# Attention and spectral mixing on eight cores: a new strip order, early loads, mixing with stationary weights, and a last pass in fp32 on two row tiles

## The diff under test

Strips are taken in another order: the other half of the image first, the own half last, and the last four strips of the sum stay in SBUF (`xs`) for the last pass. Constants, the first two transposed strips, two of eight groups of mixing weights, the constants of the later passes and three quarters of `y1` are loaded in earlier passes. `y1` is laid out by rows. In the mixing the weights are stationary (64 columns) and the mode's two values move; transposes on TensorE and copies put the result into `back`. The last pass multiplies in fp32 once per output, for the two halves of a block in partitions 0 to 33 and 64 to 97, and makes the second block's lines between the outputs of the first.

```diff
+def image(s, S):
+    return (s + S // 2) % S
+def x_transposed(shared, s):
+    return shared[:, s % XT * WP * N:(s % XT + 1) * WP * N]
+def y_rows(y1, i, HQ):
+    q = (i + HQ // 2) % HQ
+    rows = y1.shape[0] // HQ
+    return y1[rows * q:rows * (q + 1)].rearrange("h k c -> h (k c)")
+def output_order(H):
+    order = []
+    for block in reversed(range(H // 2 // min(P, H))):
+        for i in range(8):
+            order += [16 * block + 8 + (i + 4) % 8, 16 * block + i]
+    return order
+def output_tile(xs, shared, u):
+    i = u // 2 % 4
+    if u % 2:
+        return shared[:, ROW * i:ROW * (i + 1)].rearrange("p (r q c) -> p r q c", r=PS, c=C)
+    return xs[:, i].rearrange("p r i a c -> p r (i a) c")
# pass 1, SP, after its last load of x
+            for s in range(2):
+                sp.dma_start(x_transposed(shared, s), ext["x_t"][image(s, S)]).then_inc(xt_loaded[s], 16)
# pass 2, SP
-        y1v = y1.rearrange("k (s h r e) -> s r k h e", h=2, r=2, e=2 * C)
+        y1v = y1.rearrange("(s r e) k c -> s r k e c", r=2, e=4)
+                if s in (4, 6):
+                    g = s // 2 - 2
+                    sp.dma_start(early_w[:, MQ * g:MQ * (g + 1)].rearrange("p m n o -> p m (n o)"),
+                                 ext["w_mix"][MQ * g:MQ * (g + 1)].rearrange("m p e -> p m e")).then_inc(w_loaded[g], 16)
+                if s == S + 1:
+                    sp.wait_ge(qkv_ps, NC * S)
+                    for i in range(2):
+                        sp.wait_ge(y_stored[i], 64 * (S - S // HQ) // 2)
+                    for i in range(HQ - 1):
+                        sp.dma_start(shared[:, KW * C * i:KW * C * (i + 1)], y_rows(y1, i, HQ)).then_inc(y_loaded[i], 16)
# pass 3, SP
-            for q in range(HQ):
-                row = 0
-                for eo in range(2):
-                    count = len(range(eo, M2, 2))
-                    for part in range(2):
-                        at = part * M2
-                        sp.dma_start(yt[:, q, at + eo:at + M2:2], yv[q, :, row:row + count]).then_inc(y_ok, 16)
-                        row += count
...
+            i = HQ - 1
+            sp.dma_start(shared[:, KW * C * i:KW * C * (i + 1)], y_rows(y1, i, HQ)).then_inc(y_loaded[i], 16)
+            for g in range(EARLY, HELD):
+                load_weights(g)
+            sp.wait_ge(h_ps, 1)
+            order = output_order(H)
+            for i in range(4):
+                sp.dma_start(shared[:, ROW * i:ROW * (i + 1)], x1[order[2 * i + 1]]).then_inc(x1_loaded[4 + i], 16)
+            for g in range(HELD, QUADS):
+                sp.wait_ge(m_ps, g - HELD + 1)
+                load_weights(g)
# pass 3, TensorE: height transform
+            for i in range(HQ):
+                pe.wait_ge(y_loaded[i], 16)
+                for part in range(2):
+                    by = dict(start=(i == 0 and part == 0), stop=(i == HQ - 1 and part == 1))
+                    w = fwd_h[:, (i + HQ // 2) % HQ, part, :]
+                    for odd in range(2):
+                        row = EVEN + NB * part if odd else (NB + 1) * part
+                        nc.tensor.matmul(h_bank[64 * odd:64 * odd + 64, :], w,
+                                         yt[0:HB, i, row:row + NB, :].rearrange("p n c -> p (n c)"), **by)
+                    last = nc.tensor.matmul(last_bank[0:64, 0:C], w, yt[0:HB, i, (NB + 1) * part + NB, :], **by)
# pass 3, TensorE: mixing
-                        at = banks[n // NB][QW * j:QW * j + 2, (n % NB) * C:(n % NB + 1) * C]
-                        last = nc.tensor.matmul(at, mixed_in[:, m, n, :], wt[:, m, n, :], start=True, stop=not is_dc)
+                        rows, o = slice(64 * (m % 2), 64 * (m % 2) + 64), M1 * (n % 16) + m // 2 * 2
+                        at = mix_bank[n // 16][rows, o:o + 2]
+                        last = nc.tensor.matmul(at, weights(g)[:, j, n, :], mixed_in[:, m, n, :], start=True, stop=not is_dc)
...
+            for i, (n0, n1) in enumerate(PARTS):
+                for n in range(n0, n1):
+                    for twice in range(2):
+                        for odd in range(2):
+                            rows, to = slice(64 * odd, 64 * odd + 64), 64 * twice + 32 * odd
+                            last = nc.tensor.matmul(back_bank[i][to:to + 32, C * (n - n0):C * (n - n0 + 1)], mixed[rows, n, :],
+                                                    ident[rows, rows], start=True, stop=True)
# pass 4, SP
+            for u in range(COUNT):
+                sp.wait_ge(y_ok, 8 * (u // 2) + 7 + u % 2)
+                sp.dma_start(out[order[u]], flat(u)).then_inc(stored[slot(u)], 16)
+                v = u - 2
+                if v >= 0 and v + TB < COUNT:
+                    sp.wait_ge(stored[slot(v)], (v // TB + 1) * 16)
+                    sp.dma_start(flat(v), x1[order[v + TB]]).then_inc(x1_loaded[slot(v)], 16)
# pass 4, TensorE
-                            nc.tensor.matmul(y_bank[q % 4][:], w_hi[:, i, :], at, start=True, stop=False)
-                            nc.tensor.matmul(y_bank[q % 4][:], w_lo[:, i, :], at[0:KW], start=False, stop=True)\
-                                .then_inc(y_ps, 1)
+            def line_group(b, g):
...
+                for i in range(CG):
+                    for half in range(2):
+                        row = first_row + 64 * half
+                        last = nc.tensor.matmul(l_bank[n % 2][64 * half:64 * half + KW, 64 * i:64 * i + 64], back[:, CG * g + i, :],
+                                                inv_h[:, row:row + 64], start=True, stop=True)
+                last.then_inc(l_ps, 1)
+            for g in range(GC):
+                line_group(0, g)
+            for b in range(BLOCKS):
...
+                for pair in range(PAIRS):
+                    for i in range(4):
+                        for half in (1, 0):
...
+                            rows = slice(64 * half, 64 * half + KW)
+                            at = lines[rows, b % 2, PS * strip:PS * (strip + 1), :].rearrange("k r c -> k (r c)")
+                            nc.tensor.matmul(y_bank[n % YB][:], inv_w[rows, i, :], at, start=True, stop=True).then_inc(y_ps, 1)
+                    if b + 1 < BLOCKS:
+                        line_group(b + 1, pair)
```

More of the change, by code:

```diff
@@ L30 @@
 RING = 4
+XT = 3
+MQ = 4
+QUADS = M1 // MQ
+EARLY = 2
+HELD = 6
+EVEN = 2 * ((M2 + 1) // 2)
 EPS = 1e-5
@@ L99, in program @@
     S = H // PS
+    HB = min(P, H)
+    HQ = H // HB
     ctx = ExitStack()
@@ new lines, in program @@
+        consts, late_consts = sem("consts"), sem("late_consts")
+        xt_loaded = [sem(f"xt_loaded{i}") for i in range(XT)]
+        w_loaded = [sem(f"w_loaded{i}") for i in range(QUADS)]
+        y_loaded = [sem(f"y_loaded{i}") for i in range(HQ)]
+        x1_loaded = [sem(f"x1_loaded{i}") for i in range(8)]
+        pass1(nc, ext, stats1, ones, group_avg, shared, k, consts, xt_loaded, S)
+        pass2(nc, ext, x1, y1, stats1, sqsum, ones, xs, shared, early_w, k, consts, late_consts, xt_loaded, w_loaded,
+              y_loaded, S)
@@ L155, in _ @@
         def _(sp):
-            sp.dma_start(group_avg[:], ext["group_avg"]).then_inc(consts, 16)
+            sp.dma_start(group_avg[:], ext["group_avg"]).then_inc(avg_loaded, 16)
             for t in range(TB):
                 sp.dma_start(tile[:, t, :], xt[t]).then_inc(loaded[t], 16)
+            for name in ("w_in", "b_in", "mod", "ident", "head_mask"):
+                sp.dma_start(k[name][:], ext[name]).then_inc(consts, 16)
+            sp.dma_start(k["fwd_w"][:].rearrange("p e a m -> p (e a m)"), ext["fwd_w"]).then_inc(consts, 16)
+            w_rows = ext["w_out"].rearrange("(h a k) c -> a h k c", a=2, k=HD)
+            for ab in range(2):
+                sp.dma_start(k["w_out"][64 * ab:64 * ab + 64, :], w_rows[ab]).then_inc(consts, 16)
             for i in range(0, S // TB - 1):
@@ L342, in join @@
             for i in range(RING):
-                wait_apart(eng, stored[i], 16 * (S // 2 // RING), joined)
+                wait_apart(eng, stored[i], 16 * ((S // 2 - RING) // RING), joined)
             for i in range(2):
@@ L348, in _ @@
         def _(sp):
[L349 to L356, removed]
@@ L358, in load_xt @@
             def load_xt(strip):
-                sp.dma_start(xt[:, strip % XT].rearrange("p w n -> p (w n)"), ext["x_t"][strip]).then_inc(xt_loaded[strip % XT], 16)
+                sp.dma_start(x_transposed(shared, strip), ext["x_t"][image(strip, S)]).then_inc(xt_loaded[strip % XT], 16)
             def load_xs(strip):
                 slot = strip % RING
-                sp.dma_start(xs[:, slot].rearrange("p r i a c -> p (r i a c)"), ext["x"][strip]).then_inc(loaded[slot], 16)
+                sp.dma_start(xs[:, slot].rearrange("p r i a c -> p (r i a c)"), ext["x"][image(strip, S)]).then_inc(loaded[slot], 16)
@@ L365, in body @@
             def body(s):
-                if live(s, 1):
+                if live(s, 1) and s:
                     wait_item(sp, qkv_ps, s, -2, NC, NC)
```

(175 more changed lines are left out.)

220 lines of the change are left out of this document (77 added, 143 removed).

## The program it belongs to

```python
# x: (4, 512, 512, 64)
x = x + attention(group_norm(x))       # windows of 8x8 pixels, 4 heads, qkv and output projection
x = x + spectral(group_norm(x))
# spectral: keeps 32 x 17 modes of the 2-D real FFT
#   conv[b, o, m, n] = sum_i xs[b, i, m, n] * (W_real + 1j*W_imag)[m, n, i, o]
#   y = inverse FFT of conv
```

## Baseline

| | |
|---|---|
| median of 3 runs | 3334.81 us (3208.51 to 3442.32) |
| the profiled execution | 3231.63 us |
| its span on the slowest core | 3229.8 us (cores 3198.3 to 3229.8) |
| TensorE busy | 2940.3 us, 91% |
| VectorE busy | 2171.5 us, 67% |
| ScalarE busy | 1861.7 us, 58% |
| GpSimd busy | 1477.0 us, 46% |
| transfers | 340.71 MB, mean 105 GB/s |

### One profiled run, no edit

One profiled execution on the slowest core, in us unless ns is written; L12 is line 12 of the kernel. 1 busy time (PEld: TensorE's weight loads), 2 busy tenths in 40 slices (PEclk: granted clock), 3 DMA queues, 4 the chain that ended last, 5 costly groups with the idle time before them and its releaser, 6 DMA issues. The chain is left out here.

```text
span 3229.8 us, 160669 instructions; the slowest of 8 cores (3198.3 to 3229.8 us)
## 1 busy us (share of the span) xinstructions
PE 2940.3 (91%) x71806; PEld 2231.2 (69%) x71806; DVE 2171.5 (67%) x2664; ACT 1861.7 (58%) x4083; POOL 1477.0 (46%) x2052
## 2 busy tenths in 40 slices
PE   8868999999999999999999999999999999943889
PEld 1127777777787777777777777777888788722443
DVE  8966777776777777777767777777667766612454
ACT  5645666666666666666666666666656656601120
POOL 0003555555655555555555555555555555410000
PEclk9989999999999999999999999999889988966665
DMA  9972222222222222222211111111111111073778
GB/s 313 335 234 76 87 91 86 84 83 84 84 84 84 84 83 84 84 83 84 71 58 57 60 56 65 62 58 58 54 47 57 57 57 44 5 202 125 263 254 283
DMA packets 80300, 340.71 MB, mean 105 GB/s; under 512 B 28540, under 2 KB 38332, under 8 KB 42752
## 3 DMA queue, kind: packets, MB, share of 16 engines
q1 hardware_dynamic: 79616, 330.43, 30.2%
HBM read 258.55 MB, written 71.57 MB: 102 GB/s over the span
## 5 line engine op out<-in xcount | busy, mean ns | idle before, releaser
L714 POOL TENSOR_SCALAR k_heads<-k_sb,head_mask 128x256 f32<-128x256 f32 x1024 | 476.9, 478 | 807.8 <-ACT k_sb L573 807.7
L622 DVE TENSOR_REDUCE peak<-score_banks 128x16 f32<-128x1024 f32 x512 | 626.9, 1224 | 143.4 <-PE score_banks L438 126.2
L626 DVE TENSOR_TENSOR shifted<-score_banks,peak 128x1024 f32<-128x1024 f32 x512 | 626.8, 1224 | 17.6
L649 DVE TENSOR_SCALAR q_sb<-qkv_banks,b_q 128x256 f32<-128x256 f32 x512 | 247.8, 484 | 580.1 <-ACT v_diag L580 580.1
L438 PE MATMUL score_banks<-k_heads,q_sb 32*64 32x128 f32 x16384 | 580.8, 278 | 5.2 <-issue 4.2
L561 ACT ACTIVATE log_sum<-value_bank 128x256 f32<-128x256 f32 x512 | 196.6, 384 | 669.0 <-PE value_bank L480 669.0
L454 PE MATMUL turn_bank<-ident,shifted 128*128 128x128 f32 x4096 | 572.5, 284 | 8.5 <-issue 4.6
L550 ACT ACTIVATE probs<-turn_bank 128x512 f32<-128x512 f32 x1024 | 556.1, 594 | 16.4 <-PE turn_bank L454 4.0
L438 PEld LDWEIGHTS score_banks<-k_heads,q_sb 32*64 32x64 f32 x16384 | 453.1, 134 | 82.6 <-issue 51.5
L454 PEld LDWEIGHTS turn_bank<-ident,shifted 128*128 128x128 f32 x4096 | 447.7, 143 | 32.6 <-issue 8.2
L728 POOL TENSOR_TENSOR folded<-xs 128x256 f32<-128x256 f32 x512 | 362.8, 730 | 159.6 <-DVE xs L663 159.6
(11 more groups left out here) (122 smaller groups left out, 2757.1 us busy)
## 6 DMA issues: line engine op xcount, KB each, us to landing
p_x<-in_x SPq DMA_DIRECT2D x64, 1024.0 KB, 7.7
xt<-in_x_t SPq DMA_DIRECT2D x64, 1024.0 KB, 5.0
xs<-in_x SPq DMA_DIRECT2D x64, 1024.0 KB, 5.3
x<-xs SPq DMA_DIRECT2D x32, 1024.0 KB, 4.6
p_x<-x SPq DMA_DIRECT2D x32, 1024.0 KB, 9.7
out<-p_x SPq DMA_DIRECT2D x32, 1024.0 KB, 8.8
wt<-in_w_mix SPq DMA_DIRECT2D x8, 2176.0 KB, 30.1
y<-width_modes SPq DMA_DIRECT2D x128, 18.0 KB
```

What stands on the lines that cost most here:

```text
L622: nc.vector.tensor_reduce(peak[:, t % 2, :], rows, axis=AX.X, op=ALU.max).then_inc(peak_ok, 1)
L626: nc.vector.tensor_tensor(shifted[:, t % 2].rearrange("p g w h n -> p (g w h) n"), rows, peak[:, t % 2, :].unsqueeze(2).to_broadcast([P, C ...
L714: last = nc.gpsimd.tensor_scalar(k_heads[:, c % 4, :, :, h, :].rearrange("p o w n -> p (o w) n"), k_sb[:, c % 2].rearrange("p o w n -> p ( ...
```

## Expected

The prediction placed the change outside the long attention loop and had transfers set the last pass's end. It summed 3230 us less 8 (start), 6 (middle) and 58 (last pass) to about 3158 us, between 3110 and 3208.

## On the chip

Change in run time: -3.3%.

The ratio of the changed kernel to the kernel before is 0.9665, with a 95% interval of 0.9624 to 0.9707: faster by 3.4%. The medians of all executions are 3156.85 us (four runs, 3099.27 to 3230.71) and 3271.66 us before, but in two of the four runs after and two of the four before the cores of one die ran at a lower clock, so the ratio compares the others: 3099.27 and 3101.62 us after, 3207.21 and 3208.51 us before.

The account below looks back on a forecast made before the run.

Parts of the forecast that it names:

- the start: Before the first attention matmul: strip and constants load during the statistics pass, only set-up arithmetic is left; 8 us less.
- the middle: Between attention and last pass: mixing begins 34 us earlier but takes 85 us; the last pass starts 6 us earlier.
- the last pass: Final pass of 262 us: one fp32 pass eases TensorE, then transfers set the end; 204 us, 58 us less.
- The beginning of mixing: After the attention: early row loads and odd and even transforms sharing the array's columns let mixing begin 34 us earlier.
- half the columns gives 0.1, some overlap of the two column tiles 0.08: 85 us: Mixing: 1088 records, each loading 64 weight columns to move two, at 0.08 us each after overlap, 85 us.
- The row that was halved: Profile row used to price mixing: 128 weight columns, one moving column, 18 records in 3.50 us, 0.19 us each.
- the 20 us allowed for lines and the first pair: Beginning of the last pass: some 20 us for lines and the first pair, added to the transfers' 176 us.
- 184 us were allowed: Rest of the last pass: 176 us of transfers at about 335 GB/s and 8 us at the end.
- TensorE's relief: Last pass: matmuls keep TensorE busy 91.93 of 92 us and 90.69 of 96 us; one fp32 pass needs less.
- The base: Whole kernel: the time of 3230 us from which the forecast took off 8, 6 and 58 us.
- The way to the other side: Mixing: each record costs the full 0.2 us, 218 us of mixing, about 3290 us; slower by over 2% had chance 0.05.

## Afterwards

### Why the prediction was right in direction and wrong in its parts

The prediction took 8 us off the start, 6 us off the middle and 58 us off the last pass, 72 us in all, and forecast 3158 us. That the median of all four executions, 3156.85 us, is so near is luck: the executions that the ratio compares went from about 3208 to 3100 us, 107 us less, below the forecast range of 3110 to 3208 us. By stages the change took off 6, 38 and 66 us, 110 us in all; of the 38 us that the sum lacked, 32 lie in the middle and 8 in the last pass, and the start gave 2 less.

**The main cause.** The last pass became 66 us shorter and the middle 38 us. The last pass was held by TensorE and by the long way to its first output; now the transfers hold it. Three measured steps lead from 262.8 to 196.7 us (medians of eight cores). With one of its two products left out, the kernel before did its last pass in 232.9 us: 30 us were TensorE's. The changed kernel with all strips loaded in the last pass took 208.9 us, another 24 us less, though both load every strip there and TensorE holds neither. With eight strips kept or loaded early it took 196.7 us, the last 12 us. The 24 us lie ahead of the first output: in these two runs the first store comes 47 and 19 us after the last copy into `back`, and from the first store to the end they take 186 and 190 us. The traces show that way without the memset of the lines, the load of the width table and half of the line groups. Which of these carries how much was not tried; the second block's lines in a stretch of their own changed the pass by 2 us, within the spread of the cores.

**The start: nearly right.** The forecast was 8 us; the first attention matmul comes 6 us earlier (median of the cores), and on the slowest core its wait fell from 18.32 to 11.47 us.

**The beginning of mixing: right in size, its reason only in part.** The forecast was 34 us earlier, from loads during the attention and a quicker height transform; it is 36 us earlier, counted from the end of the attention. The loads carry little of it: with them back in the mixing pass, mixing still began 25 us after the attention, against 19 us with them early and 56 us before. Where the 31 us between 56 and 25 us lie can be read from the landings and the timelines of those two kernels (medians of eight cores, counted from the end of the attention). Before, `y1` had landed after 25 us and the constants queued behind it after 30 us; the transform waited for both and ended after 48 us. With late loads by whole rows `y1` had landed after 16 us, and the transform, which takes each quarter as it lands and was busy for 10.1 us instead of 17.5 us, ended after 18 us. So some 9 us are the layout of `y1`, 5 us the constants and 15 us the transform, the largest of the three; none was tried by itself. The kernel before fetched `y1` in pieces of 256 bytes at 195 GB/s while the DMA engines showed a share of 0.94; in the run with late loads by whole rows, weights among them, the stretch moved 300 GB/s at a share of 0.91. The Trainium skill, "DMA: Bandwidth & Descriptors", section "Specifications", puts the smallest transfer for full rate at 512 bytes; by that rule, the trace agrees.

**The mixing: mis-sized.** The step that failed was "half the columns gives 0.1, some overlap of the two column tiles 0.08: 85 us". The first to the last record took 58.4 us, some 53.5 ns each (1090 records), at a granted clock of 0.50. The 8 us of transposes and copies after it were 5.5 us. So the middle fell by 38 us and not by 6 us. The row that was halved had been read too low as well: its 18 records in 3.50 us include those cut by the edges of the stretch, and from start to start they stand 0.213 us apart in the trace. The Trainium skill, "TensorE: Matmul & The Clock Gate", section "LDWEIGHTS (loading the stationary operand)", gives a weight load as the number of columns divided by 1.2, in ns: 53.3 ns for 64 columns. By that rule, the trace agrees here; the row of 128 columns, 0.213 us, lies above it (106.7 ns by the rule), and the measurement decides there.

**What turning the mixing brought: next to nothing by itself.** From the first mixing record to the last copy into `back` the kernel took 65 us before and 64 us after (the medians above, subtracted). With the modes stationary and the weights loaded as in the changed kernel, the middle was 68.4 us instead of 83.3 us, so the turn itself costs 15 us; but the result then lies scattered, and on its slowest core the kernel before took 20 us from its last mixing record to the gathered result (2947.3 to 2966.9 us).

**The last pass: the new limit right, the old one too heavy.** The forecast said that transfers would set the end at 335 GB/s, 204 us in all. The trace shows 335 GB/s over 170 us, and with 24 MB of loads cut the pass fell from 196.7 to 126.5 us. The pass is 7 us shorter than forecast. Some 3 us of this are in the 20 us allowed for lines and the first pair: the first width matmul came after 11.3 us, the first store 16.7 us after the last copy; the rest lies in the 180 us from there to the end, where 184 us were allowed. But the prediction named only TensorE's relief, from its 92 busy of 92 us, as what makes room, and TensorE alone gave 30 us: the transfers stood right behind it, at a share of 0.87 and 0.75 in the two runs of width matmuls. By an estimate from these two shares, a full one would bring their 92 and 96 us down to some 152 us, 36 us less at most. The shorter way to the first output, 24 us, stood in the sum only as its 20 us and was not named as a gain.

**The base.** The sum started from the span of the profiled run, 3230 us. Its attention took 2597 us, and the same instructions took 2575 us in another run of that attention (medians of the cores); 22 us of the base were that run's. On its slowest core the granted clock was 0.89 from 2300 to 2800 us, and the other cores show 0.89 to 0.94 in that stretch or from 250 to 800 us; in the other run it was 0.99 or 1.00 in both.

**The way to the other side did not come about.** The prediction saw the kernel slower, at about 3290 us, if every mixing record cost 0.2 us; a record took 53.5 ns.

### What to carry to other kernels

A busy share of 99% can name the engine that sets the pace, but not what its relief is worth: read in the same stretch how near the next limit is (here a DMA share of 0.87 and 0.75, and 30 us gained), since the relief ends there. Sum a last pass from the way to its first output, the bytes after it at the full rate, and the last store; a shorter lead can be worth as much as a lighter engine. Here, turning a matmul so that the wide operand is stationary cost 15 us and paid only through the scatter that it saved: price such a turn per record, and price what follows it. Where a wait ends with the last of several loads, look at when each landed: here the constants landed 5 us after `y1`.

### What the runs showed of the hardware that was not expected

- While the mixing loaded 64 weight columns for every two moving ones, TensorE was busy for 15.00 of 15 us, and the granted clock was 0.50 (1.2 GHz, the lower of its two levels) for all its 58.4 us on every core. Loads of 128 columns in a single tile stood 0.213 us apart at the same clock, four times the 53.5 ns of 64 columns in two alternating column tiles; whether the alternation or the shape does this was not tried.
- In the last pass the clock was 1.00 while outputs followed each other (2905 to 2936 us) and 0.53 once TensorE waited for VectorE, which waited for loads (2936 to 3078 us). That it cost nothing there is argued from the transfers setting the pace, not tried.
- The attention, the same work in every kernel here, took between 2568 and 2604 us on single cores and runs. That spread is as large as several of the changes measured, so stages had to be compared and not spans.
- A full share of the DMA engines was not one rate: 337 GB/s at a share of 1.00 in the first pass before, 335 GB/s at 0.99 in the last pass after, and 405 GB/s at 1.00 for 15 us of the mixing, while strips and weights came in together.
